# Two attention layers and an expert layer on one core: the first batch's output projection as jobs of the last attention iteration, the gating done batch by batch

## The edit

Six things change together.

1. Batch 0's attention transposes and `wo` products become jobs of the last iteration: `att` at steps 3 and 4, `wo` at steps 28 and 32. DVE copies the transposes, adds the residual, squares and sums.
2. At the end of the iterations PE transposes batch 0's scaled tokens, and the first `up` follows at once.
3. Batch 1's `wo` products come behind `up(0, 1)`; its residual, squares, square root and scaling come on DVE and ACT between the pieces of chunk 0, its transposes at the start of chunk 1.
4. The gate, the logits and the ranking are done once for each batch, behind the pieces 2 to 5 of chunk 0 (batch 0) and of chunk 1 (batch 1).
5. ACT's table loads in the expert stage rise: Exp and back to SiLU in chunks 0 and 1, Sqrt and back to SiLU in chunk 0.
6. `f_stage` and `att_t` lie in the dead first-batch parts of `parts_cos` and `parts_rope`, so that they can be written while `probs` is in use.

```diff
+    if not more:
+        out += [(3, 0, ("att", it, 0)), (4, 0, ("att", it, 1)), (28, 0, ("wo", it, 0)), (32, 0, ("wo", it, 1))]
...
+            root_mean_squares(0)
             act.wait_ge(value_units_done, ITERS * UNITS_AN_ITERATION)
...
+            copy_xf(0)
+            copy_xf(1)
+            copy_attention(2)
+            copy_attention(3)
+            load_table(2, ACT.Silu)
             for c in range(CHUNKS):
                 for k in range(EXPERTS * HT):
+                    if c < BATCH and k == 3:
+                        load_table(3 + 2 * c, ACT.Exp)
+                        exponentials_of_logits(c)
+                        load_table(4 + 2 * c, ACT.Silu)
+                    if c == 0 and k == 9:
+                        load_table(7, ACT.Sqrt)
+                        root_mean_squares(1)
+                        load_table(8, ACT.Silu)
                     act.wait_ge(experts_done["up_products"], c * (EXPERTS * HT) + (k + 1))
                     act.wait_ge(experts_done["hidden"], c * (EXPERTS * HT) + (k + 1))
                     act.activation(gated[k % 2], ps[:, k % 2, :], ACT.Silu).then_inc(experts_done["silus"], 1)
+                    if c == 1 and k == 0:
+                        copy_xf(2)
+                        copy_xf(3)
+                    if c < BATCH and k == 1:
+                        copy_logits(c)
...
+                elif kind == "att":
+                    dve.wait_ge(aux_filled, m + 1)
+                    dve.tensor_copy(att_t[a], aux(m)).then_inc(aux_read, 1)
+                elif kind == "wo":
+                    chunk = slice(a * CHUNK, (a + 1) * CHUNK)
+                    dve.wait_ge(aux_filled, m + 1)
+                    dve.tensor_tensor(xn[:, chunk], xn[:, chunk], aux(m), ALU.add).then_inc(aux_read, 1)
+                    dve.wait_ge(aux_read, m + 1)
+                    sum_squares(a)
+                    if a == 1:
+                        mean_squares(0)
...
             for n in range(END + 1):
+                if n == END:
+                    invert_rms(0)
+                    normalise_f(0)
                 for job in JOBS_AT.get((n, 0), []):
...
+            def weight_part(b, k):
+                if k == 2:
+                    subtract_greatest(b)
+                elif k == 3:
+                    compare(b)
+                    rank(b, 0, 2)
                 elif k == 4:
+                    rank(b, 2, 6)
+                elif k == 5:
+                    weigh(b)
+            def second_batch_part(k):
+                if k == 1:
+                    add_attention(2)
+                    add_attention(3)
+                elif k in (6, 7):
...
+                    sum_squares(k - 4)
+                    if k == 7:
+                        mean_squares(1)
+                elif k == 9:
+                    invert_rms(1)
+                    normalise_f(2)
+                elif k == 10:
+                    normalise_f(3)
...
+            pe.wait_ge(probs_ready, ITERS * STEPS)
+            transpose_f(0)
+            pe.wait_ge(sums_copied, 4 * ITERS)
+            transpose_attention(2)
+            pe.wait_ge(aux_read, FILLS)
+            transpose_attention(3)
+            transpose_f(1)
+            pe.wait_ge(expert_weights_landed, 48)
+            pe.wait_ge(gating_done["copied"], 1)
+            up(0, 0)
+            pe.wait_ge(gating_done["copied"], 2)
             for c in range(CHUNKS):
+                if c == 1:
+                    pe.wait_ge(gating_done["weight_steps"], 2)
+                    transpose_f(2)
+                    transpose_f(3)
                 for k in range(1, EXPERTS * HT):
                     up(c, k)
+                    if c == 0 and k == 1:
+                        project_out(2)
+                        project_out(3)
+                    if c < BATCH and k == 2:
+                        gate(2 * c)
+                        gate(2 * c + 1)
+                    if c < BATCH and k == 3:
+                        if c == 0:
+                            pe.wait_ge(ffn_in_done["residual"], 2)
+                        transpose_logits(c)
                     if k % HT == 0:
                         down(c, k // HT - 1)
```

More of the change, by code:

```diff
@@ L270, in build @@
         gated = [part(5120 + 512 * i, CHUNK) for i in range(2)]
-        att_t = [part(6144 + 512 * i, CHUNK) for i in range(2)]
-        f_stage = [part(7168 + 512 * i, CHUNK) for i in range(2)]
+        logits_of_batch = [part(6144 + 512 * b, CHUNK) for b in range(BATCH)]
         sum_sq = s_mean
@@ L702, in _ @@
             load_table(1, ACT.Sqrt)
-            def copy_attention(c):
[L705 to L715, removed]
@@ L718, in _ @@
-            act.wait_ge(value_units_done, ITERS * UNITS_AN_ITERATION)
[L719 to L734, removed]
+            def root_mean_squares(b):
+                act.wait_ge(gating_done["mean_squares"], b + 1)
+                tiles = slice(b * SEQ_TILES, (b + 1) * SEQ_TILES)
+                act.activation(sum_sq[:, tiles], sum_sq[:, tiles], ACT.Sqrt).then_inc(gating_done["rms"], 1)
@@ new lines, in copy_logits, with exponentials_of_logits @@
+            def copy_logits(b):
+                act.wait_ge(gating_done["products"], 2 * b + 2)
+                act.activation(logits_of_batch[b], ps[:, 7, :], ACT.Copy).then_inc(gating_done["logits_copied"], 1)
+            def exponentials_of_logits(b):
+                tiles = slice(b * SEQ_TILES, (b + 1) * SEQ_TILES)
+                act.wait_ge(gating_done["weight_steps"], b * WEIGHT_STEPS + 2)
+                act.activation(g_exp[:, tiles, :], logits[:, tiles, :], ACT.Exp).then_inc(gating_done["logit_exps"], 1)
@@ L1133, in fill_banks @@
                     pe.wait_ge(sums_copied, it * 4 + a + 1)
+                elif kind == "att":
+                    pe.wait_ge(aux_read, fills_through("out", GROUPS - 1, 3))
+                elif kind == "wo":
+                    pe.wait_ge(aux_read, fills_through("att", it, a))
+                    pe.wait_ge(rest_landed, 32)
                 if kind == "cos":
@@ L1141, in fill_banks @@
                                            parts_rope[:, at:at + ROPE_GROUP_COLS], ident[:, :])
+                elif kind == "att":
+                    for t in range(CT):
+                        ins = pe.transpose(aux(m)[:, t * P:(t + 1) * P], att_causal[:, a * CT + t, :], ident[:, :])
+                elif kind == "wo":
+                    for t in range(CT):
+                        ins = pe.matmul(aux(m)[:, t * DIM:(t + 1) * DIM], att_t[a][:, t * P:(t + 1) * P], w_o[:, :],
+                                        start=True, stop=True)
                 elif kind == "neg_max":
```

190 lines of the change are left out of this document (94 added, 96 removed).

## The program it belongs to

```python
x = L0_attn_x
xn = _layernorm(x, axis=-1)
x = x + _L0_attn_ref(xn, Wq, Wk, Wv, g_scale) + _L0_ffn_ref(xn, g1, g2, wq, wk, wv, wo, gate, w1, w2, w3)

def _L0_ffn_ref(x, ...):
    x = x + _attention(_rmsnorm(x, g1), wq, wk, wv, wo)      # causal, 4 key/value heads
    x = x + _moe(_rmsnorm(x, g2), gate, w1, w2, w3)
def _moe(x, gate, w1, w2, w3):
    probs = softmax(xf @ gate); w, idx = top_k(probs, 2); w = w / sum(w)
    comb = einsum('nk,nke->ne', w, one_hot(idx, 4))
    for e in range(4):
        h = silu(xf @ w1[e]) * (xf @ w3[e])
        out = out + comb[:, e:e + 1] * (h @ w2[e])
```

## The kernel as it stood

| | |
|---|---|
| median of 3 runs | 691.45 us (690.83 to 691.85) |
| the profiled execution | 691.39 us, of which the span from first to last instruction is 689.7 us |
| PE busy | 631.6 us (92%) |
| ACT busy | 479.7 us (70%) |
| DVE busy | 361.7 us (52%) |
| mean granted TensorE clock | 0.972 of full speed |

### Its profile

The page is one execution under the profiler, slowest core; times in us unless marked ns, Lnnn a source line. Parts: engine busy times, 40 slices in busy tenths (PEclk is TensorE's granted clock), DMA queues, the critical chain, the costliest instruction groups (busy, mean ns, idle before and its releaser), DMA issues.

```text
span 689.7 us, 11207 instructions
## 1 busy us (share of the span) xinstructions
PE 631.6 (92%) x4138; PEld 284.3 (41%) x4138; DVE 361.7 (52%) x1037; ACT 479.7 (70%) x521; POOL 110.5 (16%) x257
## 2 busy tenths in 40 slices
PE   7758889999999999999999999999998789999996
PEld 6433333333333333333333333333333445566654
DVE  6586875565555555556455554553611434343333
ACT  1457868898898898889889889888997332222221
POOL 4488002102100200210210031021011200000000
PEclk8886999999999999999999999999999899999999
DMA  3002113214022120316302122030000000000000
GB/s 86 1 7 41 26 26 59 31 17 64 2 46 36 29 47 7 59 23 162 56 10 47 25 39 47 3 62 1 1 3 1 0 1 0 17 1 15 1 15 16
DMA packets 17525, 19.50 MB, mean 28 GB/s; under 512 B 6720, under 2 KB 14144, under 8 KB 17472
## 3 DMA queue, kind: packets, MB, share of 16 engines
q1 hardware_dynamic: 15072, 18.50, 15.2%
q10 hardware_dynamic: 2400, 0.30, 0.3%
HBM read 3.84 MB, written 1.05 MB: 7 GB/s over the span
## 4 chain that ended last, share of the span: by engine, by line
PE 74%; DVE 11%; ACT 8%; POOL 2%; issue 2%; DMA 1%; SPq 0%; DVEq 0%; ACTq 0%; POOLq 0%
PE ps L1197 25%; PE ps L1178 18%; PE ps L1292 6%; ACT probs L698 6%; PE ps L1278 6%; PE ps L1279 5%; PE ps L1123 5%; PE ps L1147 3%; DVE neg_piece L836 2%; DVE masked_scores L832 2%; DVE out_t L915 2%; PE ps L1140 1%; PE ps L1136 1%; DMA x_tok<-in_x 1%; PE ps L1089 1%
## 5 line engine op out<-in xcount | busy, mean ns | idle before, releaser
L698 ACT ACTIVATE probs<-ps,cos_shift 128x1024 f32<-128x1024 f32 x256 | 269.8, 1113 | 29.6 <-PE ps L1178 27.5
L701 ACT ACTIVATE probs<-ps 128x1024 f32<-128x1024 f32 (+2 forms) x160 | 144.7, 940 | 29.0 <-PE ps L1178 27.6
L832 DVE CUSTOM_DVE_ANT_0 masked_scores<-ps,mask_q 128x384 bf16<-128x384 f32 (+3 forms) x256 | 111.7, 488 | 73.7 <-PE ps L1123 73.0
L1197 PE MATMUL ps<-probs,v_cos_pad 128*32 128x512 f32 x1024 | 137.7, 610 | 0.0
L1178 PE MATMUL ps<-q_cos_t,k_cos_t 64*128 64x512 f32 x512 | 123.8, 482 | 5.0 <-ACT probs L698 3.9
L592 POOL TENSOR_SCALAR_AFFINE_SELECT probs<-probs 128x512 f32<-128x512 f32 x64 | 40.3, 635 | 404.2 <-ACT probs L701 404.2
L1178 PEld LDWEIGHTS ps<-q_cos_t,k_cos_t 64*128 64x128 f32 x512 | 48.2, 186 | 127.6 <-ACT probs L698 91.2
L739 ACT ACTIVATE probs<-ps 128x512 f32<-128x512 f32 x48 | 28.5, 597 | 96.3 <-PE ps L1279 84.9
L836 DVE TENSOR_REDUCE neg_piece<-ps 128x1 f32<-128x512 f32 x128 | 82.2, 684 | 22.8 <-PE ps L1123 22.8
L1197 PE MATMUL ps<-probs,v_causal_pad 128*32 128x512 f32 (+3 forms) x768 | 81.6, 498 | 0.3 <-POOL probs L592 0.3
L1123 PE MATMUL ps<-k_causal_t,q_causal_t 33*128 33x512 f32 (+3 forms) x384 | 64.4, 373 | 16.2 <-DVE neg_piece L836 9.0
(11 more groups left out here) (142 smaller groups left out, 458.1 us busy)
## 6 DMA issues: line engine op xcount, KB each, us to landing
q_causal_t<-parts_t_rope SPq DMA_DIRECT2D x64, 64.0 KB
q_cos_t<-parts_t_cos SPq DMA_DIRECT2D x56, 64.0 KB
k_cos_t<-parts_t_cos SPq DMA_DIRECT2D x28, 64.0 KB
k_cos_t<-parts_t_cos SPq DMA_DIRECT2D x56, 32.0 KB
parts_cos<-in_w SPq DMA_DIRECT2D x2, 768.0 KB, 5.7
x_tok<-in_x SPq DMA_DIRECT2D x4, 256.0 KB, 4.4
k_causal_t<-parts_t_rope SPq DMA_DIRECT2D x16, 64.0 KB
k_causal_t<-parts_t_rope SPq DMA_DIRECT2D x32, 32.0 KB
```

Source lines behind the costliest of these rows:

```text
L698: act.activation(step_probs(n), step_scores(n), ACT.Exp, bias=cos_shift[:, :])\
L701: act.activation(step_probs(n), step_scores(n), ACT.Exp).then_inc(probs_ready, 1)
L832: ins = dve.tensor_tensor_reduce(out=masked_scores[:, head % 2, at:at + keys], in0=scores, in1=mask_q[:, BANK - keys:BANK], scale=-1.0, sc ...
L1197: ins = pe.matmul(acc[32 * h:32 * h + 32, lo:], v, unit_probs(n)[:, h, lo:], start=j == 0, stop=True, skip_group_check=True)
```

## Timing with the edit

New time over old: 0.9816, so faster.

The changed kernel takes 678.73 us (median of 4 runs, 678.28 to 679.1), the kernel before 691.36 (4 runs, 690.83 to 691.85). The ratio is 0.9816, 95% interval 0.98 to 0.9832: 12.6 us faster, 0.8 above the predicted 677.9 and inside the range. The profiled execution took 678.28.

The account below looks back on a forecast made before the run. After a hand-over chain of short steps, PE's expert products were taken as the bound. 531.5 + 0.65 + 3.6 + 125.3 + 7.0 + 4.1 = 672.15, plus 4.2 to the span's end, gave a 677.9 us median; the sum's range was 675.8 to 679.3, 683 with two rivals.

Parts of the forecast that it names:

- lead-in: Hand-over, from the last value unit's end to the first `up`: 3.6 us, 531.5 to 535.1.
- stalls: PE's waits in the new expert stage, with 0.1 of refill after each of six: 4.1 us together.
- The last iteration: `wo` jobs at steps 28 and 32 exceed PE's spare time and delay ACT: +0.65 us, bounds 0 to 1.6.
- The late copy: Last iteration: DVE's copy freeing `acc` moves from 511.09 to 512.7, claimed covered; 1.6 if it came through whole.
- The gates: Four gates between expert products on PE, 0.86 each: 3.4 of the 7.0 us put there.
- The margins at the switches: Expert stage: SiLU 3's `hidden` ready 0.7 us before PE needs it, a table switch costing 1.41.
- rival 3: Table switches hold ACT about twice as long, 2.75 us each: 8.1 us more, so 686; chance 0.06.
- Rival 1: PE's clock falls once at the hand-over or in DVE stalls: +1.7 to +2.7, so 679.6 to 680.6; chance 0.13.
- Rival 5: Slower: PE stays at 1.2 GHz for the whole first chunk: +18.5, so 696; chance 0.04.
- rival 4: Saving given back as experts wait for batch 1's chain: 13 us of stalls, 690 to 692; chance 0.03.
- rival 2: DVE becomes the bound in chunks 0 and 1, through the ranking: +1.9 to +3, 680 to 681; chance 0.10.
- Its own signs: Listed trace checks: unit 0.65 late, PE gaps at most 0.6, clock 1.00; wrong if first `up` after 537.

Follow-up runs that it names:

- e2: Changed kernel with batch 0's two `wo` jobs moved from the last iteration to behind its last unit; ratio 0.9864 to the kernel before.
- e1: Changed kernel with POOL's additions held back until both scalings of batch 0 are done; ratio 0.9789 to the kernel before.
- e5: Changed kernel with the two gates of a batch set apart, an `up` between them; ratio 0.9836 to the kernel before.
- e3: Changed kernel without the four table loads around the gate's exponentials, SiLU standing in for Exp; ratio 0.9803 to the kernel before.
- e4: Changed kernel with one more pair of table loads (Exp, then SiLU) in each of chunks 0 and 1; ratio 0.9899 to the kernel before.
- third profile: Changed kernel run a third time, nothing altered, for comparison on the same chip; ratio 0.9811 to the kernel before.

## Afterwards

### Why the prediction was right

The sum, against the trace after:

| term | predicted | measured | from |
|---|---|---|---|
| last value unit, its end | 531.5 + 0.65 | 532.87 | 532.44 + 0.43 |
| lead-in | 3.6 | 4.24 | 537.11 - 532.87 |
| expert products | 125.3 | 125.3 | 16 x 7.83; one without a stop runs from 601.03 to 608.86 |
| put between them | 7.0 | 5.5 | 1.79 + 2 x 0.98 + 1.75 |
| stalls | 4.1 | 4.2 | the rest up to 672.08 |
| end | 4.2 | 4.1 | 676.2 - 672.08 |

- **The last iteration: mechanism right, size off by 0.59.** Of the 0.70 in the first line of the table, 0.11 lies ahead of this iteration. ACT is delayed because PE has no room at steps 28 and 32, and e2 shows that the `wo` jobs cost 1.46. The iteration grew by only 1.24, because PE's wait for row maxima at 494.6, ahead of the jobs, is 0.23 shorter than before; why was not read. Two steps failed. One is "a third of a `down`: 0.89 us": four products between scores of another shape hold PE for 1.09. The other is "0.85 for a value unit" and with it "0.2 us to spare a step"; the kernel before shows less room:

```profile
505.76 1.07 PE L1197 MATMUL ps<-probs,v_cos_pad 128*32 128x512 f32 x8
506.75 0.51 PE L1178 MATMUL ps<-q_cos_t,k_cos_t 64*128 64x512 f32 x2
507.45 0.50 PE L1178 MATMUL ps<-q_cos_t,k_cos_t 64*128 64x512 f32 x2 [0.19 <-ACT probs L698]
```

A value unit holds PE for 506.75 - 505.76 = 0.99, and PE waits 0.19 in two steps, 0.1 a step. So ACT waits four times, 1.39 in all. The late copy is covered, as the prediction said; 1.35 lies within the bounds of 0 to 1.6.
- **The lead-in: off by 0.64.** The step "scales chunk 0 (1.29 for two, so 0.65 to 0.69)" took its price from rows in which POOL was idle. In the new place POOL adds to `x_tok`. The prediction looked at PE's, ACT's and DVE's queues there and not at POOL's. e1 gives the 0.7 back.
- **The gates: 1.5 too dear.** "Four gates: 0.86 each" is right for one alone, with 0.12 of refill (e5: 0.98). Two in a row write different 32 rows of one bank and together hold PE no longer than one, so the four took 1.96 and not 3.4. The Trainium skill, "TensorEngine Tiling (Array Packing)", section "Key Properties", says that tiles of the array can execute products in parallel; the 0.98 for two agrees.
- **The stalls: right in sum, and nearly in their parts.** From slot to slot, with the 0.1 of refill behind each, `down(0, 1)` and `down(1, 1)` lose 0.55 each (predicted 0.6), `down(0, 2)` behind `hidden` 8 loses 0.36 (0.5), the two chunk boundaries 0.35 each (0.4), the last `down` 1.58 (1.6): 3.7 of the 4.2. Another 0.4 lies next to the gates, where half an `up` takes 0.95 to 0.97 and not 0.86, and the prediction has no term for it.
- **The margins at the switches held to a tenth:** 0.74 at SiLU 3 against 0.7, 1.40 from a load's start to the SiLU behind it against 1.41, and 1.40 to the square root behind the Sqrt load (562.71 to 564.11). e3 shows that nothing of the four loads reaches PE, and e4 that a second pair does beyond that margin. So rival 3, and the drain that the Trainium skill, "ScalarE: Activation LUTs", section "What ACT_TABLE_LOAD costs", adds to a load, don't hold here.
- **Rival 1, the clock at the hand-over, is real in some executions.** It did not come in the profile that the result is read from, and it did in one of the two others of the same kernel, for 1.4 us, less than its 1.7 to 2.7. So "The new order's longest gap is 0.9 us" is no guarantee. Rival 5's long stretch at 1.2 GHz and rival 4's 13 us of stalls did not appear; rival 2's bound DVE shows in nothing but the late `hidden` 5 and 8, which the sum had.
- **Outside the span** lie 678.28 - 676.2 = 2.1 us, 0.4 more than the 1.69 before. That is half of the 0.8 between forecast and median; the other half is that this execution is 0.45 under its median. e3, with four loads fewer, has 1.7 outside the span, but e4, with four more, has 1.8: the cause is open.
- **Its own signs and its range.** `hidden` 5 releases `down(0, 1)` and `down(1, 1)`, PE waits neither for SiLU 3 nor 9, and the clock holds in this profile, as it said. Three signs failed, by little: the unit is 1.35 late and not 0.65, PE waits 0.64 for the first scaling where 0.6 was to be the most, and the first `up` comes at 537.11 where "after 537" would make it wrong. All three are the two mis-sized terms above, and the cheaper gates made up for them. Windows at 0.50 came in the third profile. The end of the sum's own range, 679.3, is added up a little short: 0.95 more in the iteration and 0.7 more of stalls on 677.9 give 679.55. The measured 678.73 lies inside either.

### What to carry to other kernels

When a stage is waited for by a chain of short steps on several engines, look for where its first half could be made during the stage before, and price that as what it takes from the tightest engine there, with the duration it has between other shapes. For every moved step, look at what all engines do at the new place, also the one that neither makes nor waits for it: a price taken from a stretch where a neighbour was idle does not move with the step. A margin that hides a load is worth measuring by doubling the load: removing it showed 0.0, doubling it 6.4.

### What the runs showed of the hardware

- A DVE product of two SBUF inputs (128x512) took 1.13 and 1.27 us while POOL was adding, 0.69 and 0.68 alone; POOL's two additions took 2.95 against 2.49. A DVE copy from PSUM in the same stretch, at 532.92, kept its 0.69, and so did the residual (L961, one input in PSUM) inside POOL's addition in the kernel before, at 536.31. The engine that began first kept its time: in e2 a DVE square of 128x512 at 531.01 and 533.05 kept 0.69, and POOL's additions that began 0.11 and 0.05 behind them took 1.70 and 1.76, not 1.27. The Trainium skill, "VectorE: DVE Perf Modes", section "Two Vector instructions with no wait between them", names a second SBUF read interface of DVE's that is shared with GpSimd; the rows agree that it is the operation with two SBUF inputs that suffers.
- Two products of 32 output rows each, written to different 32 rows of a bank, took 0.98 us together and 0.98 for one. The product of another shape next to them took about 0.1 longer on either side.
- The clock at the hand-over fell in one execution and not in another of the same program, with the same waits of 0.89 and 0.64 us ahead of it; after PE's two stops of 2.2 us in e4 it fell once and stayed once. What decides it is not in the rows.
